# Issuing one pair's key transfers from ScalarE instead of from SyncE

**Profile.** The page is one execution under the profiler, slowest core; times in us unless marked ns, Lnnn a source line. Parts: engine busy times, 40 slices in busy tenths (PEclk is TensorE's granted clock), DMA queues, the critical chain, the costliest instruction groups (busy, mean ns, idle before and its releaser), DMA issues.

```text
span 413.0 us, 8823 instructions
## 1 busy us (share of the span) xinstructions
PE 375.9 (91%) x3368; PEld 312.4 (76%) x3368; DVE 267.1 (65%) x673; ACT 182.6 (44%) x364; POOL 140.9 (34%) x256
## 2 busy tenths in 40 slices
PE   8889999979599999998798878879999999999993
PEld 8779859746475677666676557869989989989991
DVE  3769955887467878677868536545646746665650
ACT  3221352236365647665645664233425334533430
POOL 4474503224233647335446554501110111011101
PEclk9999999999899999999989999988999999999999
DMA  7994057266410660057001017179988989887000
GB/s 237 297 250 122 0 157 201 77 233 185 125 52 2 167 197 29 27 145 218 29 27 51 31 39 249 45 240 409 332 291 283 312 251 314 285 310 233 26 11 6
DMA packets 61022, 67.10 MB, mean 162 GB/s; under 512 B 13236, under 2 KB 55798, under 8 KB 60980
## 3 DMA queue, kind: packets, MB, share of 16 engines
q1 hardware_dynamic: 58564, 62.36, 48.2%
q0 software_dynamic: 1728, 3.85, 2.7%
q10 hardware_dynamic: 688, 0.33, 0.3%
HBM read 43.04 MB, written 9.51 MB: 127 GB/s over the span
## 4 chain that ended last, share of the span: by engine, by line
PE 74%; DVE 12%; issue 4%; SPq 3%; DMA 3%; ACT 2%; POOL 1%; POOLq 0%; DVEq 0%; ACTq 0%
PE bank L1586 17%; PE bank L1604 7%; PE bank L1310 6%; PE bank L1396 4%; PE bank L1619 3%; PE bank L1608 3%; PE bank L1240 3%; PE bank L1230 3%; DVE mx L957 3%; PE bank L1454 2%; PE bank L1274 2%; PE bank L1375 2%; PE bank L1316 2%; PE bank L1254 2%; PE bank L1334 2%
## 5 line engine op out<-in xcount | busy, mean ns | idle before, releaser
L719 ACT ACTIVATE pT<-bank 128x512 f32<-128x512 f32 x96 | 55.1, 597 | 20.1 <-PE bank L1371 9.8
L545 POOL TENSOR_SCALAR_AFFINE_SELECT pT<-pT 128x256 f32<-128x256 f32 (+1 forms) x96 | 45.9, 487 | 48.0 <-ACT pT L719 47.1
L625 POOL DMA_INDIRECT out_dram<-region_q x20 | 19.4, 970 | 122.1 <-DVE region_q L1133 114.3
L808 ACT ACTIVATE hT_high<-bank 128x384 fp32r<-128x384 f32 (+1 forms) x48 | 21.8, 454 | 75.8 <-PE bank L1586 75.8
L1155 DVE SCALAR_TENSOR_TENSOR hT_low<-bank,hT_high 128x384 fp32r<-128x384 f32 (+1 forms) x48 | 24.6, 513 | 33.6 <-ACT hT_high L808 33.6
L957 DVE TENSOR_REDUCE mx<-bank 128x2 f32<-128x512 f32 x64 | 42.5, 682 | 2.3 <-PE bank L1341 2.1
L1586 PE MATMUL bank<-xdT,region_k 128*128 128x160 f32 x256 | 36.1, 299 | 0.0
L1586 PEld LDWEIGHTS bank<-xdT,region_k 128*128 128x128 f32 x256 | 35.1, 190 | 0.0
L1604 PE MATMUL bank<-w_high,hT_high 128*128 128x256 f32 x128 | 34.1, 293 | 0.0
L1604 PE MATMUL bank<-w_low,hT_high 128*128 128x256 f32 x128 | 32.7, 283 | 0.0
L651 ACT ACTIVATE oT<-bank 128x256 f32<-128x256 f32 (+1 forms) x42 | 17.4, 415 | 28.8 <-PE bank L1396 23.4
(11 more groups left out here) (216 smaller groups left out, 933.6 us busy)
## 6 DMA issues: line engine op xcount, KB each, us to landing
region_k<-in_L_ffn_w_dram SPq DMA_DIRECT2D x14, 1024.0 KB, 7.3
region_w<-in_L_ffn_w_dram SPq DMA_DIRECT2D x7, 1024.0 KB, 6.5
region_v<-in_L_ffn_w_dram SPq DMA_DIRECT2D x7, 1024.0 KB, 6.3
region_q<-parts SPq DMA_DIRECT2D x48, 128.0 KB
region_k<-parts SPq DMA_DIRECT2D x48, 128.0 KB
region_q<-in_L_ffn_w_dram SPq DMA_DIRECT2D x4, 1024.0 KB, 7.9
region_q<-slots SPq DMA_DIRECT2D x21, 130.0 KB, 4.2
slots<-blank SPq DMA_DIRECT2D x1, 2600.0 KB, 13.6
```

The source lines that it names most:

```text
L545: pool.affine_select(out=view, in_=view, compare_op=ALU.is_ge, fill=0.0, base=0, pattern=[[0, heads], [1, P]], channel_multiplier=-1).then ...
L719: act.activation(pT[:, n % 6, :], bank[2 + n % 2], ACT.Exp, scale=1.0 / D ** 0.5).then_inc(exp_ok, 1)
```

**Starting point.**

| what | value |
|---|---|
| time, median of 3 runs | 413.44 us (412.78 to 414.41) |
| profiled execution, its own time | 414.74 us |
| span of the profiled execution | 413.0 us |
| busy: PE (TensorE) / DVE (VectorE) | 375.9 us (91%) / 267.1 us (65%) |
| busy: ACT (ScalarE) / POOL (GpSimd) | 182.6 us (44%) / 140.9 us (34%) |
| PE busy from 104 to 108 us, and from 108 to 110.3 us | 2.05 of 4.00 us, 0.07 of 2.30 us |
| granted TensorE clock, 100 to 110.3, 110.3 to 114, 114 to 118 us | 1.00, 0.60, 0.94 |

**Computes.**

```python
q = query @ wq + bq            # query = layernorm(x)
k = key @ wk + bk              # key = value = context
v = value @ wv + bv
q = q.reshape(B, S, H, dh)     # H = 16, dh = 16
k = k.reshape(B, S, H, dh)
v = v.reshape(B, S, H, dh)
scores = jnp.einsum('bqhd,bkhd->bhqk', q, k)
causal = jnp.triu(jnp.ones((S, S), scores.dtype), k=1) * INF
attn = jax.nn.softmax((scores - causal) / SCALE, axis=-1)
out = jnp.einsum('bhqk,bkhd->bqhd', attn, v).reshape(B, S, D)
return out @ wo + bo
```

**Modification.** The twelve transfers of k for the second pair are no longer issued by SP but by ScalarE, in four groups of three: the high part of each half g after ScalarE's own `middle` (steps 14 and 16), the two lower parts in steps 15 and 17, after a wait for VectorE's `split`. The transfers of q and the zero rows of that pair stay on SP, and so does everything of the other pairs. Bytes, layouts and TensorE's wait are unchanged.

```diff
@@ -377,6 +377,8 @@
                 if n == 0 and p >= 1:
                     zero_rows(p)
+                if p == 1 and which == 1:
+                    return
                 sp.wait_ge(pj_act, 10 * p + 5 + n)
                 for c, combo in enumerate(COMBOS):
                     if combo[which] == 0:
@@ -711,6 +713,18 @@
                 copy(parts[:, which, g, 1, :], qk[:, g, :]).then_inc(mid_ok, 1)
 
+            def stack_k(n, high):
+
+                g = n % 2
+                if high:
+                    act.wait_ge(pj_act, 10 + 5 + n)
+                else:
+                    act.wait_ge(split_ok, 2 * G + n + 1)
+                for c, combo in enumerate(COMBOS):
+                    if (combo[1] == 0) == high:
+                        act.dma_start(kst[c:KS:len(COMBOS), 1, g * HG:(g + 1) * HG, :], parts[:, 1, g, combo[1], :]
+                                      ).then_inc(stack_in[1], 16)
+
             def exps(b, u, j):
                 n = 3 * (NU * b + u) + j
                 act.wait_ge(st_pe, n + 1)
@@ -768,6 +782,10 @@
                     project(*piece_at(T))
                 if split_at(T, MIDDLES):
                     middle(*split_at(T, MIDDLES))
+                if split_at(T, MIDDLES) in ((1, 2), (1, 3)):
+                    stack_k(split_at(T, MIDDLES)[1], True)
+                if split_at(T, STACKS) in ((1, 2), (1, 3)):
+                    stack_k(split_at(T, STACKS)[1], False)
                 for b, v in visits_at(T, ACT_VISITS):
                     if b < B - 1:
                         visit(b, v)
```

**Estimate beforehand.** SP's queue bounded the second pair's start; moving k removes that wait, but ScalarE's issues delay the exponentials and scores by 2.2 to 3.7 us. 413.44 + 2.7 gives about 416.1 us, range 412.3 to 418.6.

**Outcome.** Run time went up by 0.76%.

| | before | after |
|---|---|---|
| time, median of 22 runs each | 412.27 us | 414.41 us |
| ratio, with its 95% interval | | 1.0076 [1.0047, 1.0104] |
| profiled execution, its own time / span | 414.74 / 413.0 us | 416.50 / 414.5 us |

A forecast was written before the change was run, and what follows sets the result against it.

The forecast's parts named there:

- The wait for k goes: Ahead of the second pair's first scores: issuing k elsewhere removes TensorE's 3.49 us wait, a gain of at most some 4 us.
- Twelve issues on ScalarE at 0.50 to 0.63 us each, 6 to 7.6 in all: ScalarE's order: twelve issues cost 6 us at its own rate, 7.6 at SP's, ahead of exponentials that TensorE waits for.
- The fourth exponential at 105.1 to 106.6 us: On ScalarE: issues, activations and waits for VectorE delay this exponential's end from 98.4 us; the sixth shifted product needs it.
- Scores at 112.4 to 113.9 us, 2.2 to 3.7 later: Second pair's first scores on TensorE: projection and warming follow the delayed sixth shifted product, so they start after 110.23 us.
- TensorE idles in several shorter pieces instead of one, so I leave the clock as it was: TensorE ahead of the second pair's scores: idle time is split up, so no change of clock was priced.
- the delay stays: Behind the second pair's first scores: TensorE is nearly full, so 2.7 us is added to 413.44, about 416.1 us.
- The other side: ScalarE's issues well under 0.3 us or beside activations: exponentials hardly slip, about 410.5 us; faster by over 0.5% given 0.14.

The follow-up runs named there:

- second trace: The changed kernel run once more without further edits, against the kernel before, for another trace; ratio 1.0092 [1.0045, 1.0140].

**Why the prediction was right, and where it wasn't.**

The prediction was 416.1 us from 413.44, a slowdown of 2.7 us; measured were 3.1 us (1.9 to 4.3). The time came out, its composition didn't.

**The main cause, in two parts.** First, the changed kernel's ScalarE issues transfers ahead of exponentials that TensorE needs: the second pair's scores start 2.5 us later (2.9 in a second trace). With twelve small, useless transfers issued there and k left on SP they start 2.95 us later as well, so this part is shown to be ScalarE's time. It is worth 1.0 to 1.3 us in the end. Second, SP's stream lost twelve issues. With twelve small issues put back into SP's stream, and k still issued by ScalarE, the kernel took only 0.8 us (-0.5 to 2.0) more than before. So by these runs about 2.3 of the 3.1 us (0.6 to 4.1) hang on SP's stream; the traces show a way for 0.4 us of them, and the rest isn't explained.

**The wait for k goes: right.** TensorE stood 3.49 us for it; after, its scores follow the warming matmuls without a wait.

**Twelve issues on ScalarE at 0.50 to 0.63 us each, 6 to 7.6 in all: too low. The fourth exponential at 105.1 to 106.6 us: right, at the lower edge, by two errors that cancel.** The twelve took 2.25, 1.98, 1.89 (0.61 and 1.28) and 1.88 us, 8.0 in all and 0.67 each, and that exponential ended at 105.10 us. What made up for it is overlap: issues ran beside activations, such as the first of them (both began at 93.62 us) and the first of the last group (102.58 us, beside an exponential begun at 102.55). The prediction had added the two up one after the other. The Trainium skill's page "DMA: Bandwidth & Descriptors", section "Issuing engines are not separate DMA queues", says that starting transfers from several engines saves only the sequencer's time for starting them, which is usually small beside the transfer. In the traces one start took 0.67 us beside 2.39 us for the last transfer to land, by the chain of waits of before; but twelve starts in a row take 8.0 us, so here that time was the larger matter.

**Scores at 112.4 to 113.9 us, 2.2 to 3.7 later: right, but by another way.** They started at 113.12 us, 2.89 later, of which 0.36 were there before the change acts. TensorE's shifted products stand in a fixed order, each waiting for the exponential two before it, and the prediction let the sixth wait for the fourth exponential. It didn't: it began at 105.97 us, 0.87 behind that exponential's end. TensorE had stood 4.00 us for the second exponential instead, and then took 3.72 us at half clock for a projection that took 1.97 before. That the two ways end so near each other is luck.

**"TensorE idles in several shorter pieces instead of one, so I leave the clock as it was", and "the delay stays": this step failed.** It idled in one piece of 4.00 us, and the clock fell to 0.50 there instead of behind the wait for k, where it had been 0.60. The fall was nearly free at its new place: with 60 matmuls put into the 4.00 us wait the clock stayed up and the scores came only 0.37 us earlier, since TensorE then waited 1.15 us for ScalarE. And at its old place it is missed: from the second pair's first to its second block of scores it takes 3.16 us now (113.12 to 116.28) and took 4.71 (110.23 to 114.94). That gives back 1.55 us. From TensorE's transposition of the first sequence's maxima, ahead of the change, to that of the fourth sequence's, behind it, the changed kernel needs 64.24 us (64.57 in the second trace) beside 63.25: the mechanism that the prediction priced at 2.7 us is worth 1.0 to 1.3.

**What it left out made up for it.** The third pair, which the change doesn't touch, starts its scores 1.9 to 2.3 us behind SP's last issue of its k in every trace, so SP's order sets it. From the pair's zero rows to its last k, SP needs 18.73 and 18.42 us in the two traces of the changed kernel, beside 17.66 before and 18.04 with the small issues put back. Of this 0.4 us is a pause of SP that lay among the second pair's k before (104.15 to 104.60 us) and now lies behind the third pair's zero rows (136.00 to 136.46). It comes six issues behind the second pair's last q transfer in both kernels, so it moved because twelve issues between are gone. The rest is mostly the size of one long issue: 2.07 and 1.88 us in the changed kernel, 1.54 before, 1.93 with the small issues put back, where its like took 0.6. The gap ahead of the third pair's scores grew from 0.97 us to 2.43 and 1.75; in the first trace the clock then fell to 0.50 and 3.1 us were lost by the fifth sequence's maxima, in the second it stayed and 0.8 were lost. That the time came out rests on this second part, which the prediction didn't have: luck.

**The other side was nearer than it looked.** The prediction gave 410.5 us if the exponentials hardly slip. With only k's six high parts on ScalarE they slip less (the fourth ends at 101.41 us), ScalarE no longer waits for VectorE's split, and the kernel took 407.6 us, 5.5 under before. The idea behind the change wasn't wrong; twelve issues, with the waits for the split, were too many for that stretch of ScalarE.

**What makes an issue long.** The seven traces have three issues of SP over 1 us each from 86 to 206 us, and every one of the 21 starts within 0.5 us of a packet of the queue q8, of the kind "instruction". In the kernel before and the changed one the packet ahead of the third pair's last q parts lies 12.9 to 13.2 us ahead of the fourth sequence's maxima. With 60 matmuls more in TensorE's stream, and SP's stream the changed kernel's, it came at 132.5 us in place of 139.9, where SP issues nothing, and the q transfers there took 1.89 us for three in place of 3.36. So the place of the long issue goes with TensorE's stream, and SP's stream only decides which issue stands there. Why an issue is long beside such a packet no run shows.

**What stays open.** Single traces don't carry the 2.3 us. From the first to the eighth sequence's maxima the changed kernel takes 145.6 and 145.2 us, before took 141.3, and with the small issues put back it is 141.3 again. But with TensorE's wait filled, SP's stream being the changed kernel's, it is 141.1, and with k on SP and the small issues on ScalarE, SP's stream whole, 144.5; and in the second trace of the changed kernel 3.0 us of it were lost between the last two of these maxima, at a clock of 0.50, where SP issues three small transfers only. The granted clock, averaged over all runs, was 0.981 in the changed kernel's second set beside 0.986 of before, and 0.985 beside 0.985 with the small issues put back. So most of the 2.3 us may be clock that falls at one place or another; why it is lower in the changed kernel no run shows. The spans (413.0 and 414.5 us) can't be split further either: in the trace of before the clock was 0.58 from 274 to 280 us, in the expert stage, and 32 expert matmuls there took 7.31 us, which took 4.59 in the changed kernel's.

**What to carry to other kernels.**

An issue on a compute engine costs that engine's order its whole length and every wait ahead of it, so count issues against the idle time of that engine in that very stretch: six without a wait for VectorE's split fitted here (5.5 us faster) and twelve with it didn't (3.1 us slower). When TensorE's stop moved, its fall in clock moved with it; price both places, for here the fall was nearly free behind another engine (0.37 us) and a gain where it was missing (1.55 us). Compare traces by stretches of TensorE's order, past the place of the change too: a shorter stream on one queue carried a pause of 0.46 us into a stage that nobody edited. When a single instruction is long without a wait, look at what the DMA queues carry at that moment.

**What the runs showed of the hardware.**

- ScalarE's issues of these transfers took 0.63 us each in a closed group (1.88 us for three), the rate of SP's (1.89 for three), and those of 32 bytes a partition nearly as much (1.79 to 2.00 for three on ScalarE, 8.17 for twelve on SP): the size of a transfer hardly entered.
- An issue could begin beside or even ahead of the activation that stands before it in ScalarE's order (both at 93.62 us; 100.58 us beside 101.02), but no activation behind a group began before the group's last issue had ended: 1.67 and 3.44 us of idle activation engine stand ahead of the first two exponentials.
- Single issues on SP took 1.1 to 2.3 us where their like took 0.6. All 21 of them in seven traces (86 to 206 us) start within 0.5 us of an "instruction" packet on the DMA queue q8; 60 matmuls more in TensorE's stream moved one such packet from 139.9 to 132.5 us.
- SP pauses 0.45 to 0.46 us six issues behind the second pair's last q transfer, whatever these issues are, and about 1 us later a packet of the kind "instruction" runs on the queue q14 (105.0 to 105.5 us before, 137.0 to 137.5 us in the changed kernel).
- A gap ahead of the third pair's scores cost the clock in one execution (2.43 us idle, 0.50 behind it) and not in another (1.75 us idle, 1.00 behind it).
